# The constants of the delta stage, loaded on the attention stage's queue into tiles that live for the whole program

## The chip, the cores and the metric

The kernel runs on all 8 cores of one Trainium2 chip. Each core computes one of 8 sequences (512 rows of 256 channels) with the same weights, and no core waits for another. The metric is the time of the slowest core in microseconds (us). Each core has five engines that run in parallel and hand work on through semaphores: TensorE (PE, matrix products), VectorE (DVE), ScalarE (ACT), GpSimd (POOL) and SyncE (SP), which here issues nearly all DMA transfers. Each of them works strictly in the order of its own instructions; one that waits holds up all behind it.

## The reference, cut to what matters

The whole is a tower of layers: attention, a gated delta network, a mixture of experts, a long convolution and a low-rank network. The change concerns the border between the first two. Of the delta network this is computed (h is the normalised input, 512 x 256; 8 heads of 128):

```
q = l2norm(silu(h @ Wq));  k = l2norm(silu(h @ Wk));  v = silu(h @ Wv)
beta = sigmoid(h @ Wb)
g = -exp(A_log) * softplus(h @ Wa + dt_bias);   alpha = exp(g)
for each row t:
    S = S * alpha_t
    delta = (v_t - k_t S) * beta_t
    S = S + outer(k_t, delta)
    o_t = q_t S * scale
out = (rms_norm(o) * o_norm_w * silu(h @ Wg)) @ Wo
```

The loop is computed in blocks of 128 rows, with 128 x 128 masks (`upto`, `beyond`, `ones`, `past`) in place of the order of rows.

## The kernel before, in words

The program is a row of stages, each a block of its own: `attention_stage`, `delta_stage`, then experts, convolution and low-rank network. At the end of a block all engines of the core meet, so an instruction written in the delta stage can't be issued before the attention stage has ended on all engines. Within a stage the order on each engine is written out by hand.

**The end of attention.** SP fetches and stages the stacked queries and keys, loads `wout` and `bo` (lines 664 and 665), loads Wk and Wq of the delta stage into `room`, which exists for the whole program (`projections.load`, line 979, called twice), and then makes two hops of row sums through memory (lines 668 to 680): wait until ScalarE has copied a block of sums (`copied`), store, fetch in another layout, wait for DVE's reciprocal (line 803), store, fetch spread out. ScalarE issues eight small transfers of its own in this stage (negated row maxima, line 730). DVE ends with the first normalisation (`first_norm`), PE with the tables of the convolution's taps.

**The start of delta.** SP issues seven loads, all on one semaphore `weights_in`: `wab` (the gate weights Wb and Wa side by side, 256 x 16), `dtb` and `alog` (rows of 8 numbers, broadcast to 128 partitions), and four masks of 64 KB each. Then it stores the taps (8 transfers, line 471), loads Wg, waits for the taps to be stored, and loads Wv, `yinit` and `onw`. PE transposes the normalised rows (line 2082), makes six warm-up transposes (line 2085), waits for DVE's copies of them and for `weights_in` (all seven loads: `IN = 7 * 16`), and multiplies with `wab` (line 2091, 16 products). Then come the projections with Wk and Wq (line 1899), each weight cut in a high part (ScalarE, line 1345) and a low part (DVE, line 1245), and the transposes (line 1889). DVE copies the transposes (line 1802), cuts RT and Wk, waits for `weights_in`, computes the gate inputs from PE's product (line 1604), cuts Wq, writes the normalised rows and runs a chain of small operations for `g` and `Kn` (to line 1650). PE's cumulative products (line 2103) need `g`. ScalarE cuts Wk and Wq, waits for `weights_in` and computes `expa` (line 1513). POOL clears `Y` and `T64`. None of the tiles of the seven loads is written again.

What stands on the three waits is this:

```
pe.wait_ge(weights_in, IN)      # before the products with wab, line 2091
dve.wait_ge(weights_in, IN)     # before gate_inputs(), line 1604
act.wait_ge(weights_in, IN)     # before expa, line 1513
```

Of the kernel before, what the change touches and what calls it, by code (L numbers as in the profile page):

```python
# [7 lines left out]
F32 = mybir.dt.float32  # L8
F32R = mybir.dt.float32r
# [4 lines left out]
P = 128  # L14
# [6 lines left out]
ND = D // P  # L21
# [3 lines left out]
GH, DK = 8, 128  # L25
# [11 lines left out]
class Handoff:  # L37
# [4 lines left out]
    def __init__(self, ctx, nc, name, uses=("x",), depth=1):  # L42
        self.depth = depth
        self.full = ctx.enter_context(nc.semaphore(name + "_full"))
        self.free = ctx.enter_context(nc.semaphore(name + "_free"))
        self.at = {u: k for k, u in enumerate(uses)}
        self.n = len(self.at)
# [124 lines left out]
class TapTables:  # L172
# [58 lines left out]
    def load(self, eng, w):  # L231
        eng.dma_start(self.given[:, :], w["given"]).then_inc(self.params_in, 16)
# [286 lines left out]
            .then_inc(self.rooted, 1)  # L519


def attention_stage(nc, w, ident, minus_half, resid, projections, taps_room, spare_room, first_norm):

    PAIRS = NH // 2
    QUADS = NH // 4
# [12 lines left out]
    with ExitStack() as ctx:  # L538
# [89 lines left out]
        @block.sync  # L628
        def _(sp):
            x = w["x"][0].rearrange("(j p) d -> p j d", p=P)  # L630
            for k in range(2):
                some = slice(2 * k, 2 * k + 2)
                sp.dma_start(resid[:, some, :], x[:, some, :]).then_inc(x_in[k], 16)
            wqkvT = w["wqkvT"].rearrange("(c p) n -> p c n", p=P)
            sp.dma_start(wqkv[:, :, 0:D], wqkvT[:, :, 0:D]).then_inc(qk_in[0], 16)
            sp.dma_start(wqkv[:, :, D:2 * D], wqkvT[:, :, D:2 * D]).then_inc(qk_in[1], 16)
            sp.dma_start(wqkv[:, :, 2 * D:], wqkvT[:, :, 2 * D:]).then_inc(v_in, 16)
            sp.dma_start(bv[:, :], w["bv"].partition_broadcast(P)).then_inc(v_in, 16)

            sp.wait_ge(hi_done, 1)  # L640
            sp.wait_ge(zeros_done, 1)
            direct(sp, qstack, qk_hi, 0, (0, 1))
            sp.dma_start(staged[0, 0, 0], part(qk_hi, 0)).then_inc(staged_in[0], 16)
            sp.wait_ge(lo_done, 1)
            direct(sp, qstack, qk_lo, 0, (2,))
            sp.dma_start(staged[0, 0, 1], part(qk_hi, 0)).then_inc(staged_in[0], 16)
            sp.dma_start(staged[0, 0, 2], part(qk_lo, 0)).then_inc(staged_in[0], 16)
            sp.wait_ge(hi_done, 2)
            for slot in (0, 2):
                sp.dma_start(staged[0, 1, slot], part(qk_hi, 1)).then_inc(staged_in[0], 16)  # L650
            sp.wait_ge(lo_done, 2)
            sp.dma_start(staged[0, 1, 1], part(qk_lo, 1)).then_inc(staged_in[0], 16)
            sp.wait_ge(staged_in[0], 6 * 16)
            fetch(sp, 0, 1)
            sp.wait_ge(hi_done, 4)
            sp.wait_ge(lo_done, 4)
            for source, which, slot in ((qk_hi, 0, 0), (qk_hi, 0, 1), (qk_lo, 0, 2),
                                        (qk_hi, 1, 0), (qk_lo, 1, 1), (qk_hi, 1, 2)):
                sp.dma_start(staged[1, which, slot], part(source, 2 + which)).then_inc(staged_in[1], 16)
            sp.wait_ge(staged_in[1], 6 * 16)  # L660
            sp.wait_ge(shifted[0], 2 * 16)
            fetch(sp, 1, 0)
            sp.wait_ge(shifted[1], 2 * 16)
            sp.dma_start(wout[:, :, :], w["wout4"].rearrange("(g p) n -> p g n", p=P)).then_inc(late_in, 16)
            sp.dma_start(bo[:, :], w["bo"].partition_broadcast(P)).then_inc(late_in, 16)
            for n in range(2):
                projections.load(sp, w, n)
            for g in range(HOPS):
                sp.wait_ge(copied, g + 1)
                sp.dma_start(sums[0, g], held[g][HD:P:2 * HD, :]).then_inc(sums_out, 16)  # L670
                sp.wait_ge(sums_out, (g + 1) * 16)
                sp.dma_start(inverse[:, g, :], sums[0, g].rearrange("i (a t) -> (i a) t", a=P // QUADS))\
                  .then_inc(sums_in, 16)
                sp.wait_ge(inverted, g + 1)
                sp.dma_start(sums[1, g].rearrange("i (a t) -> (i a) t", a=P // QUADS), inverse[:, g, :])\
                  .then_inc(inverse_out, 16)
                sp.wait_ge(inverse_out, (g + 1) * 16)
                for i in range(QUADS):
                    sp.dma_start(spread[g][2 * HD * i:2 * HD * (i + 1), :],
                                 sums[1, g, i:i + 1, :].partition_broadcast(2 * HD)).then_inc(spread_in, 16)  # L680
# [298 lines left out]
        sp.dma_start(self.whole(n), w[self.NAMES[n]].rearrange("(c p) n -> p c n", p=P)).then_inc(self.loaded[n], 16)  # L979


class ExpertWeights:


# [66 lines left out]


def delta_stage(nc, w, ident, minus_half, resid, residual_norm, used, room, qkvg, wq_rooms, projections, experts,
                stored_taps, taps, first_norm):

# [11 lines left out]
    with ExitStack() as ctx:  # L1069
        def sb(name, shape, dt=F32):  # L1070
            return ctx.enter_context(nc.sbuf_tensor(name, shape, dt))

        def sem(name):
            return ctx.enter_context(nc.semaphore(name))

        with ExitStack() as early:
# [2 lines left out]
        ogT, hT = sb("ogT", [P, GH, P]), sb("hT", [P, GH, P])  # L1079
        wq_hi, wq_lo = ([tile[:, n % 2, :, :] for tile in (kq, vg) for n in range(2)]  # L1080
                        for kq, vg in zip((kq_hi, kq_lo), wq_rooms))
        wab, dtb, alog, expa = sb("wab", [P, ND, 2 * GH]), sb("dtb", [P, GH]), sb("alog", [P, GH]), sb("expa", [P, GH])
        onw = sb("onw", [P, 1])
        upto, beyond, ones = sb("upto", [P, P]), sb("beyond", [P, P]), sb("ones", [P, P])
        past, past_r, ident_r = sb("past", [P, P]), sb("past_r", [P, P], F32R), sb("ident_r", [P, P], F32R)
        yinit = sb("yinit", [P, P // 16, N32])

        mean, rs = first_norm.mean, first_norm.rs
# [103 lines left out]
        place = {use: i % 4 for i, use in enumerate(ring)}  # L1192
        tb = [Bank(ctx, nc, f"g_tri{k}", ring[k::4]) for k in range(4)]

        weights_in, masks_in = sem("g_weights_in"), sem("g_masks_in")
        late_in = [sem(f"g_late_in{k}") for k in range(3)]
        expa_done = sem("g_expa_done")
        hi_done = sem("g_hi_done")
# [48 lines left out]

        @block.sync
        def _(sp):
            for to, name in ((wab, "wab"),):  # L1250
                sp.dma_start(to[:, :, :], w[name].rearrange("(c p) n -> p c n", p=P)).then_inc(weights_in, 16)
            sp.dma_start(dtb[:, :], w["dtb"].partition_broadcast(P)).then_inc(weights_in, 16)
            sp.dma_start(alog[:, :], w["alog"].partition_broadcast(P)).then_inc(weights_in, 16)
            sp.dma_start(upto[:, :], w["upto"]).then_inc(weights_in, 16)
            sp.dma_start(beyond[:, :], w["beyond"]).then_inc(weights_in, 16)
            sp.dma_start(ones[:, :], w["ones"]).then_inc(weights_in, 16)
            sp.dma_start(past[:, :], w["past"]).then_inc(weights_in, 16)
            stored_taps.store(sp, taps)
            projections.load(sp, w, G_)
            stored_taps.wait(sp)  # L1260
# [1630 lines left out]
def tower(nc, w, out):  # L2891

    taps = nc.dram_tensor("taps", (S, D), F32).ap()
    with ExitStack() as ctx:
        def sb(name, shape, dt=F32):
            return ctx.enter_context(nc.sbuf_tensor(name, shape, dt))

        ident, minus_half = sb("ident", [P, P]), sb("minus_half", [P, NT, GH])
        resid = sb("resid", [P, NJ, D])

        room = sb("room", [P, 6, GH, DK])
        out_stored = ctx.enter_context(nc.semaphore("out_stored"))
        projections = Projections(ctx, nc, room)
        stored_taps, first_norm = StoredTaps(ctx, nc, room[:, 4]), FirstNorm(ctx, nc, room[:, 5])
        first_used, last_used = attention_stage(nc, w, ident, minus_half, resid, projections, room[:, 4],
                                                 room[:, 4:6], first_norm)
        norm = Norm(ctx, nc, minus_half)
        wq_rooms = [sb(name, [P, 2, ND, GD], F32R) for name in ("vg_hi", "vg_lo")]
        qkvg = sb("qkvg", [P, 4, GH, DK])
        expert_weights = ExpertWeights(ctx, nc, wq_rooms, qkvg)  # L2910
        delta_stage(nc, w, ident, minus_half, resid, norm, range(first_used, last_used + 1), room, qkvg, wq_rooms, projections, expert_weights,
                    stored_taps, taps, first_norm)
        expert_weights.rest(ctx, nc)
        spectrum = Spectrum(ctx, nc, room, qkvg[:, 3, :, :])
        last_weights = LowRankWeights(ctx, nc)
        experts_stage(nc, w, resid, ident, norm, expert_weights, spectrum,
                      last_weights, taps)
        convolution_stage(nc, resid, norm, spectrum, last_weights)
        low_rank_stage(nc, w, resid, ident, norm, last_weights, out, out_stored)
# [106 lines left out]
```

## Time and profile before

| | |
|---|---|
| time, median of 3 runs | 549.29 us (546.85 to 568.28) |
| profiled execution | 550.03 us, span of its slowest core (core 5) 548.2 us |
| spans of the eight cores | 534.6 to 548.2 us |
| PE busy, share of the span | 462.4 us, 84% |
| DVE busy | 311.0 us, 57% |
| ACT busy | 278.4 us, 51% |
| POOL busy | 213.6 us, 39% |
| DMA | 36.89 MB, mean 67 GB/s |

All times in a trace are counted from the core's first instruction. "Idle" of an engine is time between two of its instructions, and its releaser is what ended the wait. The clock that was granted to TensorE is given in shares of 2.4 GHz; 0.5 is the low level of 1.2 GHz.

### The profile page before, as it was taken

What the parts mean: (1) busy time and instruction counts of PE and PEld (TensorE: products, weight loads), DVE (VectorE), ACT (ScalarE), POOL (GpSimd) and SP (SyncE); (2) the same over time, 40 slices, a digit from 0 to 9 for tenths busy, and PEclk for the clock granted to TensorE, in tenths of its full rate; (3) what the DMA queues carried; (4) which work ended last, traced back from release to release, by engine and by line L of the source; (5) the groups of instructions that cost most, each with busy time, mean ns of one, the idle gap of its engine ahead of it and who ended that gap; (6) DMA issues with size and microseconds to landing.
All of it is one profiled execution on the core that took longest, in us unless ns stands there. A gap on an engine that the chain in (4) does not pass through costs nothing. (4 is left out here: it accounts for less than half of the span.)

```text
span 548.2 us, 7916 instructions; the slowest of 8 cores (534.6 to 548.2 us)
## 1 busy us (share of the span) xinstructions
PE 462.4 (84%) x2890; PEld 348.3 (64%) x2890; DVE 311.0 (57%) x750; ACT 278.4 (51%) x491; POOL 213.6 (39%) x157
## 2 busy tenths in 40 slices
PE   6846738899699795949989799879999999998977
PEld 4412213337577574737968688767788888896742
DVE  0773615336466789787768733644945555456511
ACT  1488587651746993555444334227555455441042
POOL 6299999970206101010010100276985553103400
PEclk8855957859579997898999989999999999998978
DMA  5476230100070122710300102006386131000001
GB/s 131 164 181 110 53 156 2 43 0 1 18 206 5 45 49 53 246 20 2 64 6 1 20 1 106 0 9 222 93 261 238 31 77 34 1 2 1 1 1 38
DMA packets 38477, 36.89 MB, mean 67 GB/s; under 512 B 22691, under 2 KB 29454, under 8 KB 38438
## 3 DMA queue, kind: packets, MB, share of 16 engines
q1 hardware_dynamic: 38070, 35.79, 23.1%
q10 hardware_dynamic: 368, 0.59, 0.4%
q8 instruction: 23, 0.38, 0.3%
q14 instruction: 16, 0.13, 0.1%
HBM read 30.67 MB, written 5.28 MB: 66 GB/s over the span
## 5 line engine op out<-in xcount | busy, mean ns | idle before, releaser
L810 DVE TENSOR_REDUCE maxima<-scores 128x2 f32<-128x1024 f32 x32 | 38.1, 1220 | 36.8 <-PE scores L864 36.8
L1321 POOL TENSOR_TENSOR ro<-osum,minus_half 128x8 f32<-128x8 f32 x4 | 6.5, 1636 | 129.5 <-DVE osum L1750 129.5
L739 ACT ACTIVATE probs<-scoresT 128x512 f32<-128x512 f32 x64 | 34.7, 595 | 16.5 <-PE scoresT L889 13.1
L889 PE MATMUL scoresT<-qstack,kstack 64*128 64x512 f32 x64 | 26.6, 640 | 19.0 <-ACT probs L739 14.3
L2437 DVE SCALAR_TENSOR_TENSOR pre<-m_ups,b,up 128x512 f32<-128x512 f32 (+1 forms) x27 | 20.1, 745 | 39.5 <-ACT up L2345 39.1
L2345 ACT ACTIVATE up<-m_ups,b 128x512 f32<-128x512 f32 (+1 forms) x27 | 18.5, 685 | 44.4 <-PE m_ups L2517 44.4
L889 PEld LDWEIGHTS scoresT<-qstack,kstack 64*128 64x128 f32 x64 | 12.4, 253 | 33.4 <-ACT probs L739 26.4
L1350 ACT ACTIVATE qkvg<-g_front 128x512 f32<-128x512 f32 x32 | 18.6, 598 | 25.0 <-PE g_front L1899 24.9
L864 PE MATMUL scores<-kstack,qstack 64*128 64x512 f32 x64 | 20.5, 635 | 11.3 <-DVE maxima L810 5.5
L1686 DVE TENSOR_TENSOR ytmp<-yrow,mblk 128x60 f32<-128x60 f32 (+24 forms) x124 | 26.3, 212 | 5.0 <-DMA mblk<-g_blocks 0.3
L1687 DVE TENSOR_TENSOR yrow<-yrow,ytmp 128x60 f32<-128x60 f32 (+24 forms) x124 | 26.2, 211 | 4.3
L899 PE MATMUL heads<-probs,vones 128*32 128x256 f32 x256 | 28.1, 527 | 0.0
L1317 POOL TENSOR_TENSOR rk<-norm,minus_half 128x8 f32<-128x8 f32 x4 | 6.6, 1639 | 53.1 <-DVE norm L1639 53.1
L2424 DVE TENSOR_TENSOR m_hT_lo<-pre,m_hT_hi 128x512 fp32r<-128x512 f32 (+1 forms) x27 | 23.1, 856 | 7.3 <-ACT pre L2331 7.3
L2511 PE MATMUL m_ups<-m_XT_hi,vg_hi 128*128 128x512 f32 (+1 forms) x60 | 24.1, 402 | 1.5 <-DVE pre L2437 0.8
L864 PEld LDWEIGHTS scores<-kstack,qstack 64*128 64x128 f32 x64 | 7.8, 240 | 26.7 <-DVE maxima L810 15.1
L2511 PE MATMUL m_ups<-m_XT_hi,vg_lo 128*128 128x512 f32 (+1 forms) x60 | 23.6, 393 | 0.0
L2285 POOL TENSOR_TENSOR m_rest_lo<-w,m_rest_hi 128x512 fp32r<-128x512 f32 (+1 forms) x12 | 12.9, 1095 | 23.8 <-ACT m_rest_hi L2339 23.8
L1025 POOL TENSOR_TENSOR vg_lo<-qkvg,vg_hi 128x352 fp32r<-128x352 f32 x20 | 20.7, 1063 | 0.4
L2495 PE MATMUL m_outs<-m_rest_hi,m_hT_hi 128*128 128x256 f32 (+1 forms) x72 | 20.5, 284 | 0.0
L2495 PE MATMUL m_outs<-m_rest_hi,m_hT_lo 128*128 128x256 f32 (+1 forms) x72 | 20.3, 282 | 0.0
L2495 PE MATMUL m_outs<-m_rest_lo,m_hT_hi 128*128 128x256 f32 (+1 forms) x72 | 20.1, 280 | 0.0
(404 smaller groups left out, 1341.8 us busy)
## 6 DMA issues: line engine op xcount, KB each, us to landing
qkvg<-in_w SPq DMA_DIRECT2D x9, 704.0 KB, 6.5
w<-in_w2a SPq DMA_DIRECT2D x9, 256.0 KB
staged<-qk_hi SPq DMA_DIRECT2D x8, 256.0 KB, 5.5
mblk<-g_blocks SPq DMA_DIRECT2D x16, 128.0 KB, 2.7
inv<-in_inv SPq DMA_DIRECT2D x1, 2048.0 KB, 13.3
staged<-qk_lo SPq DMA_DIRECT2D x4, 256.0 KB, 5.5
room<-in_Wk SPq DMA_DIRECT2D x1, 1024.0 KB, 7.1
room<-in_Wq SPq DMA_DIRECT2D x1, 1024.0 KB, 9.1
```

Source lines behind the costliest of these rows:

```text
L739: act.activation(probs[:, n % RING, i, :], scoresT[:, i % 2, :], ACT.Exp, scale=0.25)\
L810: dve.tensor_reduce(maxima[:, t, 2 * p:2 * p + 2], scores[:, 2 * (u % 2):2 * (u % 2) + 2, :], AXX, ALU.max).then_inc(score_free, 1)
L864: mm = pe.matmul(scores[:, 2 * (u % 2) + j, :], qstack[rows, p, t * P:(t + 1) * P], kstack[rows, p, :], start=True, stop=True)
L889: pe.matmul(scoresT[:, i % 2, :], kstack[rows, p, t * P:(t + 1) * P], qstack[rows, p, :], start=True, stop=True).then_inc(scoreT_full, 1)
L899: mm = pe.matmul(heads[32 * i:32 * i + 32, g % 2, cols], vones[:, t, 4 * g + i, :], probs[:, n % RING, i, cols], start=(t == 0 and half == ...
L1025: ins = pool.tensor_tensor(self.lo[e % self.RING][:, i, c, :], self.whole[e % 2][:, i, c, :], self.hi[e % self.RING][:, i, c, :].bitcast(F ...
L1686: inv(dve, dve.tensor_tensor(ytmp[:, 0:r, 0:n], known, coupling, ALU.mult))
L1687: inv(dve, dve.tensor_tensor(yrow[:, 0:r, j + 1:], yrow[:, 0:r, j + 1:], ytmp[:, 0:r, 0:n], ALU.subtract))
L2424: dve.tensor_tensor(hT_lo[0:s, e % 2, m, :], pre[0:s, k, :], hT_hi[0:s, e % 2, m, :].bitcast(F32), ALU.subtract).then_inc(hid_done, 1)
L2437: dve.scalar_tensor_tensor(out=pre[0:s, k, :], in0=ups[0:s, k, 1, :], scalar=b13[0:s, e, 1, m:m + 1], in1=up[0:s, k, :], op0=ALU.add, op1= ...
L2495: mm = pe.matmul(outs[:, k, j // 2, (j % 2) * D:(j % 2 + 1) * D], a[0:rows, k, m, j * P:(j + 1) * P], b[0:rows, m, :], start=(m == 0 and i ...
L2511: pe.matmul(ups[0:s, k, i, :], a[e % weights.RING][:, i, c, cols], XT_hi[:, c, :], start=(c == 0 and a is weights.hi), stop=False)
```

## The change

A new class `DeltaMasks` holds the seven tiles and their semaphore. It is made before the attention stage and lives for the whole program (2240 bytes of each partition). Its `load` issues the same seven transfers in the same order; it is called on SP in the attention stage, behind the loads of Wk and Wq and ahead of the hops. In the delta stage the tiles are names for those of `DeltaMasks`, and SP begins with the stores of the taps. The three waits are unchanged.

```diff
@@ attention_stage, SP @@
             for n in range(2):
                 projections.load(sp, w, n)
+            delta_masks.load(sp, w)
             for g in range(HOPS):
                 sp.wait_ge(copied, g + 1)
@@ new class @@
+class DeltaMasks:
+    def __init__(self, ctx, nc):
+        def sb(name, shape):
+            return ctx.enter_context(nc.sbuf_tensor(name, shape, F32))
+
+        self.wab, self.dtb, self.alog = sb("wab", [P, ND, 2 * GH]), sb("dtb", [P, GH]), sb("alog", [P, GH])
+        self.masks = {name: sb(name, [P, P]) for name in ("upto", "beyond", "ones", "past")}
+        self.loaded = ctx.enter_context(nc.semaphore("g_weights_in"))
+
+    def load(self, sp, w):
+        sp.dma_start(self.wab[:, :, :], w["wab"].rearrange("(c p) n -> p c n", p=P)).then_inc(self.loaded, 16)
+        for name, tile in (("dtb", self.dtb), ("alog", self.alog)):
+            sp.dma_start(tile[:, :], w[name].partition_broadcast(P)).then_inc(self.loaded, 16)
+        for name, tile in self.masks.items():
+            sp.dma_start(tile[:, :], w[name]).then_inc(self.loaded, 16)
@@ delta_stage @@
-        wab, dtb, alog, expa = sb("wab", [P, ND, 2 * GH]), sb("dtb", [P, GH]), sb("alog", [P, GH]), sb("expa", [P, GH])
+        wab, dtb, alog, expa = delta_masks.wab, delta_masks.dtb, delta_masks.alog, sb("expa", [P, GH])
-        upto, beyond, ones = sb("upto", [P, P]), sb("beyond", [P, P]), sb("ones", [P, P])
-        past, past_r, ident_r = sb("past", [P, P]), sb("past_r", [P, P], F32R), sb("ident_r", [P, P], F32R)
+        upto, beyond, ones, past = (delta_masks.masks[n] for n in ("upto", "beyond", "ones", "past"))
+        past_r, ident_r = sb("past_r", [P, P], F32R), sb("ident_r", [P, P], F32R)
-        weights_in, masks_in = sem("g_weights_in"), sem("g_masks_in")
+        weights_in, masks_in = delta_masks.loaded, sem("g_masks_in")
@@ delta_stage, SP @@
-            for to, name in ((wab, "wab"),):
-                sp.dma_start(to[:, :, :], w[name].rearrange("(c p) n -> p c n", p=P)).then_inc(weights_in, 16)
-            sp.dma_start(dtb[:, :], w["dtb"].partition_broadcast(P)).then_inc(weights_in, 16)
-            sp.dma_start(alog[:, :], w["alog"].partition_broadcast(P)).then_inc(weights_in, 16)
-            sp.dma_start(upto[:, :], w["upto"]).then_inc(weights_in, 16)
-            sp.dma_start(beyond[:, :], w["beyond"]).then_inc(weights_in, 16)
-            sp.dma_start(ones[:, :], w["ones"]).then_inc(weights_in, 16)
-            sp.dma_start(past[:, :], w["past"]).then_inc(weights_in, 16)
             stored_taps.store(sp, taps)
             projections.load(sp, w, G_)
```

## Rows read from the trace of the kernel before

**Rows 1.** Comparison of the cores: span and mean granted TensorE clock.

```profile
core 2: 544.2 us, clock 0.895
core 3: 542.1 us, clock 0.882
...
core 5: 548.2 us, clock 0.882
```

**Rows 2.** Waits, core 5, 143:170: who waited for whom, us, times, longest.

```profile
PE g_state L2091 <- DMA past<-in_past: 4.5, 1, 4.5
...
ACT expa L1513 <- DMA past<-in_past: 0.6, 1, 0.6
```

**Rows 3.** Timeline of SP's queue, core 5: start us, us, engine, line, operation.

```profile
65.31 0.47 SPq L979 DMA_DIRECT2D room<-in_Wq  x1
81.14 0.61 SPq L670 DMA_DIRECT2D sums<-wqkv  x1
...
144.03 0.40 SPq L1251 DMA_DIRECT2D wab<-in_wab  x1
...
146.87 0.43 SPq L1257 DMA_DIRECT2D past<-in_past  x1
147.34 6.23 SPq L471 DMA_DIRECT2D taps<-room  x8
...
155.14 0.38 SPq L979 DMA_DIRECT2D room<-in_Wv  x1
```

**Rows 4.** Waits of SP's queue over the whole span, core 5.

```profile
SPq L675 <- DVE inverse L803: 14.3, 2, 12.2
```

**Rows 5.** Timeline of PE, core 5, 144:170; idle time before and its releaser in brackets.

```profile
144.07 1.94 PE L2082 MATMUL g_front<-ident,room 128*128 128x128 f32 x8 [1.48 <-PEq L538]
145.81 1.49 PE L2085 MATMUL g_tri<-ident 128*128 128x128 f32 x6
151.79 3.56 PE L2091 MATMUL g_state<-wab,gu 128*128 128x16 f32 x16 [4.50 <-DMA past<-in_past]
155.20 1.20 PE L1899 MATMUL g_front<-kq_hi,RT_hi 128*128 128x512 f32 x2
...
159.31 0.63 PE L1899 MATMUL g_front<-kq_hi,RT_lo 128*128 128x512 f32 x2
...
165.23 1.03 PE L1889 MATMUL g_tri<-ident,qkvg 128*128 128x128 f32 x8
167.37 1.09 PE L1889 MATMUL g_tri<-ident,Kn 128*128 128x128 f32 x8 [1.10 <-DVE Kn L1650]
168.30 0.31 PE L2103 MATMUL g_state<-g,upto 128*128 128x32 f32 x2
```

**Rows 6.** Timeline of DVE, core 5, 144:156.

```profile
146.05 1.29 DVE L1802 COPY gu<-g_front 128x512 f32<-128x512 f32 x2 [5.20 <-PE g_front L2082]
...
148.59 2.35 DVE L1245 TENSOR_TENSOR kq_lo<-room,kq_hi 128x1024 fp32r<-128x1024 f32 x2
155.47 0.19 DVE L1604 TENSOR_TENSOR t<-g_state,dtb 128x32 f32<-128x32 f32 x1 [4.53 <-PE g_state L2091]
```

**Rows 7.** DVE's gate inputs (line 1604) on cores 0, 2, 3 and 4.

```profile
149.34 0.19 DVE L1604 TENSOR_TENSOR t<-g_state,dtb 128x32 f32<-128x32 f32 x1 [3.00 <-PE g_state L2091]
...
147.90 0.19 DVE L1604 TENSOR_TENSOR t<-g_state,dtb 128x32 f32<-128x32 f32 x1 [0.66 <-PE g_state L2091]
...
146.59 0.19 DVE L1604 TENSOR_TENSOR t<-g_state,dtb 128x32 f32<-128x32 f32 x1 [1.71 <-PE g_state L2091]
...
141.82 0.19 DVE L1604 TENSOR_TENSOR t<-g_state,dtb 128x32 f32<-128x32 f32 x1
```

**Rows 8.** Timeline of PE, core 4: the cumulative products.

```profile
154.65 0.31 PE L2103 MATMUL g_state<-g,upto 128*128 128x32 f32 x2
```

**Rows 9.** Timeline of ScalarE, core 5: the cut of Wv.

```profile
179.24 1.90 ACT L1345 ACTIVATE vg_hi<-room 128x2048 fp32r<-128x2048 f32 x1
```

More of the change, by code:

```diff
@@ L519, in pool_root, with attention_stage @@
             .then_inc(self.rooted, 1)
-def attention_stage(nc, w, ident, minus_half, resid, projections, taps_room, spare_room, first_norm):
+def attention_stage(nc, w, ident, minus_half, resid, projections, taps_room, spare_room, first_norm, delta_masks):
     PAIRS = NH // 2
@@ L1053, in delta_stage @@
 def delta_stage(nc, w, ident, minus_half, resid, residual_norm, used, room, qkvg, wq_rooms, projections, experts,
-                stored_taps, taps, first_norm):
+                stored_taps, taps, first_norm, delta_masks):
     HG = 4
@@ L2903, in tower @@
         projections = Projections(ctx, nc, room)
+        delta_masks = DeltaMasks(ctx, nc)
         stored_taps, first_norm = StoredTaps(ctx, nc, room[:, 4]), FirstNorm(ctx, nc, room[:, 5])
         first_used, last_used = attention_stage(nc, w, ident, minus_half, resid, projections, room[:, 4],
-                                                 room[:, 4:6], first_norm)
+                                                 room[:, 4:6], first_norm, delta_masks)
         norm = Norm(ctx, nc, minus_half)
@@ L2911, in tower @@
         delta_stage(nc, w, ident, minus_half, resid, norm, range(first_used, last_used + 1), room, qkvg, wq_rooms, projections, expert_weights,
-                    stored_taps, taps, first_norm)
+                    stored_taps, taps, first_norm, delta_masks)
         expert_weights.rest(ctx, nc)
```

## The prediction

> **What bounds the kernel now.** The first view is the comparison of cores. The time is that of the slowest core, core 5 with a span of 548.2 us; cores 2 and 3 come next with 544.2 and 542.1 [rows 1]. The profiled execution took 550.03 us, so 1.8 us lie around the span; the median of the three runs shown is 549.29, 0.7 below it. In such a kernel a saving counts only as far as it is made on the core that ends last, and only until another core is the last one.
>
> Then I read the place of the change: the start of the delta stage. The table of waits shows TensorE (PE) idle for 4.5 us until the load of `past` has landed (the last of the seven, all on one semaphore), and VectorE (DVE) idle for 4.5 us behind PE's gate products [rows 2]. The queue of SyncE (SP) tells why: the seven loads stand behind the end of the attention stage and leave only at 144.03 to 147.34, at once followed by the stores of the taps [rows 3]. `past` is issued at 146.87 and releases PE at 151.79, 4.9 us later.
>
> **The seven loads go to attention's queue.** They move to a point behind the load of Wq, which core 5 issues at 65.31 [rows 3]. Seven issues there cost what they cost here, 147.34 - 144.03 = 3.31 us of SP, so SP is through at about 65.8 + 3.3 = 69.1 us. What is queued behind them is the first hop of the row sums at 81.14, which waits for ScalarE; 12 us lie between, and I cost this at nothing. They carry some 280 KB (four masks of 64 KB, wab 16 KB, two rows of 4 KB). Their reader comes 75 us later, so they have landed. SP's is the only queue they are moved past: none is issued by ScalarE or POOL, before or after.
>
> If those 12 us were gone, each further microsecond would delay the hop; behind it SP waited for DVE's reciprocal for up to 12.2 us [rows 4], a reserve of about the same size. So the cost in attention is 0, with 0 as the lower end, too, since nothing in attention gets less to do. For the upper end I take the whole gain, as the second rival.
>
> **At the start of the delta stage** three things change.
>
> First, PE. Its warm-up transposes begin at 145.81 and end near 147.3; DVE's copies of RT, for which PE waits next, end at 146.05 + 1.29 = 147.34 [rows 5, 6]. Without the weights PE can start its 16 gate products at 147.4 and not at 151.79. They took 3.56 us, at the low clock, and so would end at about 151.0.
>
> Second, what is late next. DVE is busy cutting Wk until 148.59 + 2.35 = 150.94 [rows 6], so the gate inputs on DVE (line 1604) can't come before that, whatever PE does. Before, DVE took them 0.12 us after PE's end. New start: 151.0 + 0.1 = 151.1, where it was 155.47 [rows 6]. **The gain is 4.4 us.** The bounds are near: 4.5 if PE's products run at the high clock and DVE alone sets the time (0.15 us more), and 4.0 if some other latency of the landing was in it. ScalarE waited 0.6 us for the same semaphore [rows 2], less than DVE gains, so it is ready too.
>
> Third, does the gain live on? From line 1604 PE's cumulative products (line 2103) follow after 168.30 - 155.47 = 12.83 us [rows 5, 6]. On core 4 DVE had no idle time before line 1604, so it already ran as the changed kernel would: there it is 154.65 - 141.82 = 12.83 us [rows 7, 8]. The distance is set by DVE's own chain of small operations and doesn't depend on when the weights came. PE waited 1.10 us for DVE's `Kn` even on core 5 [rows 5]. So the whole 4.4 us goes through to line 2103, and from there on the stage is one chain of handoffs without a clock of its own.
>
> **SP's other work** moves by 3.31 us: the stores of the taps begin at 144.03, and Wg and Wv follow at about 150.3 and 151.8, where Wv was at 155.14. Wv is first read by ScalarE at 179.24 with no idle time before it [rows 3, 9]; with the chain 4.4 us earlier it is wanted at 174.8, some 23 us after its issue. I cost it at nothing; had this cover been thin, 1.1 us (4.4 - 3.3) would come back as a wait. The same tiles of constants, moved to other addresses, are read by the same instructions: no row prices an address, so I take 0 and let the half microsecond above cover it on both sides.
>
> **The sum against the profiled execution.** Core 5: 548.2 - 4.4 = 543.8. The other cores gain less: the idle time of DVE before line 1604 is 3.00 us on core 0, 0.66 on core 2, 1.71 on core 3 and none on core 4 [rows 7]; cores 1, 6 and 7 repeat this with 0.2 to 1.9. Core 2 would end at 544.2 - 0.6 = 543.6. So core 5 and core 2 end together, and the time is 543.8 + 1.8 = **545.6 us**. Why core 5 waited longest can be read too: it came last to this point (its line 1604 stands at 155.47, those of the others at 141.8 to 149.3), when the others were fetching Wg and Wv. A late core is both likely to be the slowest and hit the most. I don't take off the 0.7 us by which the median is lower, as core 2 stands in the way of more.
>
> **Rivals.**
>
> *The last core isn't the one that waited.* Which core ends last depends on the clock that it was granted: from line 1604 to its end core 5 needs 392.7 us, core 2 396.3, core 3 395.5 [rows 1, 6, 7]. If a core such as 2 or 3 is last, the change is worth 0.6 to 1.7 us, and the median of 549.29 becomes 547.6 to 548.7; call it 548. Against it: in the one execution that I can see the late core was the last. For it: core 2 was but 4 us behind. Chance 0.24.
>
> *It is given back in attention.* The masks' packets would run beside the transfers of attention and make the hops or the negated maxima late by as much as is won: 550.0, no change. The rows give two reserves of some 12 us [rows 3, 4], so 0.06. By the Trainium skill ("DMA: Bandwidth & Descriptors", section "Issuing engines are not separate DMA queues") transfers of all issuing engines run on the same 16 DMA engines and interleave, which is what would let SP's masks slow ScalarE's small transfers. No row here shows such a delay around 70 us.
>
> *TensorE's clock becomes the bound, and it is slower.* On core 5 the first five pairs of matmuls of K's projection took 159.31 - 155.20 = 4.11 us (0.82 each, at the low clock of 1.2 GHz but for the last), the 13 after them 165.23 - 159.31 = 5.92 (0.46 each, at the high one) [rows 5]. If the rise failed to come within these projections once PE starts earlier, 13 pairs would cost 13 x 0.36 = 4.7 us more and the 16 transposes behind them about 1.8 (8 took 1.94 in the stage's first line, at the low clock, and 1.09 here). 6.5 less the 1.10 us that PE waited is 5.4 [rows 5]: 545.6 + 5.4 = 551.0, slower than before by 1. It decides once the rise comes over 4.1 + 1.1 / 0.45 = 6.5 us after the first pair. Against it: the first pair keeps its place against DVE's line 1604 (0.3 us before it), and the rises of all eight cores lie 3.0 to 4.4 us behind the first pair. Chance 0.06.
>
> *The clock rises earlier and gives more.* Without the idle time PE could be at the high clock from its first pair on: 5 x 0.36 = 1.8 us, and 543.8 in all. The equal 12.83 us of cores 4 and 5 speak against it, as DVE sets that distance: chance 0.02. The Trainium skill ("TensorE: Matmul & The Clock Gate", section "HAM oscillation — how this bites in real kernels") says that idle gaps of the engine bring the clock down, and so is for this case; in these rows the clock was low before the gap already (eight transposes in 1.94 us).
>
> *It doesn't do what it says.* The seven loads wait for nothing and have 75 us; the end of PE's idle time would stay where it is only if `past` weren't its reason. Core 4, where DVE had no idle time at all, excludes this but for 0.01.
>
> **The numbers.** Forecast 0.61 (545.6, own range 543 to 547.5), and the rivals in their order 0.24, 0.06, 0.06, 0.02 and 0.01. The range runs from 542.4 (the fastest run shown, 546.85, less the full 4.4) to 549.5, which takes in the first rival with a little room for the draw of the runs and leaves out most of the others. What a measurement of this kernel can tell from no change is about 2%, or 11 us. No case here comes near: the largest wait that the change can remove is 4.5 us. Faster by over 2%: 0.02, slower: 0.02, within: 0.96.
>
> **What would show it.** In the changed profile: DVE's line 1604 stands 6.9 to 7.1 us after PE's first transpose of the stage on every core (before: 6.9 to 11.4); no idle time of PE on `past`; line 2103 still 12.83 us after line 1604; SP's hop of the row sums still released by ScalarE and not by its own queue; the first store of the taps at once at the stage's start. I am wrong if line 2103 follows later than 12.9 us (the third rival), if the attention stage ends later on all cores (the second), or if the eight cores gain as said and the time stays (the first).

## The result and the profile after

The changed kernel takes 545.13 us (median of 11 runs, 543.45 to 547.44), the kernel before 549.40 in the same rounds. The ratio is 0.9939 with a 95% interval of 0.9916 to 0.9963: 3.4 us less, between 2.0 and 4.6, so clear of no change and well under 2%. The forecast was 545.6. The profiled execution took 544.95 us. In some executions of any of these kernels the cores of one die run longer at a lower granted clock; the ratios, and the means of spans below, leave these executions out, while the medians, 4.3 us apart, are those of all runs.

The slowest core is now core 2. The class moved all line numbers: the transposes are at line 2094 (2082 before), the gate products at 2103, DVE's gate inputs at 1616, the cumulative products at 2115, the projections at 1911. The comparison of cores of the changed kernel:

```profile
core 1: 534.5 us, clock 0.898
core 2: 543.1 us, clock 0.884
core 3: 532.6 us, clock 0.913
core 4: 542.7 us, clock 0.880
...
core 7: 541.3 us, clock 0.889
```

PE's timeline on core 2, to be laid beside [rows 5] (start, duration, engine, line; idle time before it and its releaser in brackets):

```profile
141.20 1.94 PE L2094 MATMUL g_front<-ident,room 128*128 128x128 f32 x8 [1.46 <-PEq L538]
142.93 1.49 PE L2097 MATMUL g_tri<-ident 128*128 128x128 f32 x6
144.59 3.57 PE L2103 MATMUL g_state<-wab,gu 128*128 128x16 f32 x16 [0.18 <-DVE gu L1814]
148.00 1.20 PE L1911 MATMUL g_front<-kq_hi,RT_hi 128*128 128x512 f32 x2
...
154.03 0.62 PE L1911 MATMUL g_front<-kq_lo,RT_hi 128*128 128x512 f32 x2
...
159.15 1.04 PE L1901 MATMUL g_tri<-ident,qkvg 128*128 128x128 f32 x8
160.17 1.09 PE L1901 MATMUL g_tri<-ident,Kn 128*128 128x128 f32 x8
161.10 0.31 PE L2115 MATMUL g_state<-g,upto 128*128 128x32 f32 x2
```

The 4.50 us in front of the gate products have become 0.18, and what releases them is DVE's copy. DVE's timeline on the same core, beside [rows 6]:

```profile
143.17 1.29 DVE L1814 COPY gu<-g_front 128x512 f32<-128x512 f32 x2 [4.84 <-PE g_front L2094]
...
145.71 2.35 DVE L1265 TENSOR_TENSOR kq_lo<-room,kq_hi 128x1024 fp32r<-128x1024 f32 x2
148.27 0.19 DVE L1616 TENSOR_TENSOR t<-g_state,dtb 128x32 f32<-128x32 f32 x1 [0.21 <-PE g_state L2103]
```

The gate inputs stand 148.27 - 141.20 = 7.07 us after the stage's first transpose, where it was 11.40 on core 5 before. On the eight cores this distance is 7.07 or 7.08 (four cores), 6.78 (three, with PE's products at the high clock for most or all of the time) and 6.10 (one, where the transposes, too, were at the high clock). Its mean over the cores fell from 8.59 to 6.84, by 1.75. (In e0_after, the same kernel again, it is 6.97.) From there to the cumulative products it is 161.10 - 148.27 = 12.83 us, as before, and 12.81 to 12.83 on all cores.

Behind that point a part of the gain is given back. DVE's copy of `yinit` comes later in its list. It stood 183.45 - 155.47 = 27.98 us after the gate inputs on core 5 before, and stands 177.05 - 148.27 = 28.78 us after them on core 2 now. On the way to it DVE waits longer for ScalarE's squares. First core 5 before, then core 2 now:

```profile
169.21 1.22 DVE L1636 TENSOR_REDUCE norm<-sq 128x8 f32<-128x1024 f32 x1 [0.56 <-ACT sq L1358]
183.45 0.29 DVE L1677 COPY yrow<-yinit 128x256 f32<-128x256 f32 x1
...
163.13 1.22 DVE L1648 TENSOR_REDUCE norm<-sq 128x8 f32<-128x1024 f32 x1 [1.68 <-ACT sq L1370]
177.05 0.28 DVE L1689 COPY yrow<-yinit 128x256 f32<-128x256 f32 x1
```

On the eight cores this distance was 27.98 to 28.00 us before; now it is 28.00 to 29.67, 28.64 on average. The part on why the prediction was right comes back to it.

SP's queue on core 2, beside [rows 3]:

```profile
66.47 0.47 SPq L980 DMA_DIRECT2D room<-in_Wq  x1
66.98 0.47 SPq L995 DMA_DIRECT2D wab<-in_wab  x1
...
71.60 1.20 SPq L999 DMA_DIRECT2D past<-in_past  x1
80.21 0.61 SPq L671 DMA_DIRECT2D sums<-wqkv  x1
...
141.15 5.33 SPq L471 DMA_DIRECT2D taps<-room  x8
...
148.03 0.40 SPq L980 DMA_DIRECT2D room<-in_Wv  x1
```

And its waits over the whole span:

```profile
SPq L676 <- DVE inverse L804: 14.3, 2, 11.9
SPq L671 <- ACT wqkv L760: 8.5, 2, 7.4
```

The first hop is still released by ScalarE, after 7.4 us of waiting, and the wait for DVE's reciprocal is 11.9 us long (12.2 before [rows 4]). The seven issues behind 2 MB of weights took more than I had reckoned, from 66.98 to 72.80, and the hop didn't feel it.

### The profile page after: what moved, and what is told of

It reads as the page before. It is cut to its first block and busy times, and to the rows that moved or that the text cites. A ratio compares the mean times of both kernels' runs of the same rounds, so it can differ in the third digit from the quotient of the medians.

```text
span 543.1 us, 7916 instructions; the slowest of 8 cores (532.6 to 543.1 us)
## 1 busy us (share of the span) xinstructions
PE 466.8 (86%) x2890; PEld 351.3 (65%) x2890; DVE 311.7 (57%) x750; ACT 278.7 (51%) x491; POOL 213.6 (39%) x157
## 5 line engine op out<-in xcount | busy, mean ns | idle before, releaser
L740 ACT ACTIVATE probs<-scoresT 128x512 f32<-128x512 f32 x64 | 34.7, 595 | 16.1 <-PE scoresT L890 12.7
L890 PEld LDWEIGHTS scoresT<-qstack,kstack 64*128 64x128 f32 x64 | 12.4, 249 | 30.9 <-ACT probs L740 23.9
## 6 DMA issues: line engine op xcount, KB each, us to landing
inv<-in_inv SPq DMA_DIRECT2D x1, 2048.0 KB, 12.8
```

The lines of the kernel that those rows point to most:

```text
L740: act.activation(probs[:, n % RING, i, :], scoresT[:, i % 2, :], ACT.Exp, scale=0.25)\
L890: pe.matmul(scoresT[:, i % 2, :], kstack[rows, p, t * P:(t + 1) * P], qstack[rows, p, :], start=True, stop=True).then_inc(scoreT_full, 1)
```

## The experiments

The question they had to settle is what the gain consists of. Theory W: it is the wait at the start of the delta stage, and nothing else. Its rivals: the other work of SP (taps, Wg and Wv leave 3.3 us earlier, with less traffic beside them), or the new addresses. A second question came up with the result: why the time fell by 3.4 us when the stage's start became shorter by only 1.75 on the average core.

Each kernel was timed in five rounds beside the kernel before. e1 to e4 shared a median of 548.92 us for it, and e0, e5, e6 and e7 one of 549.36.

**e0_after**, the changed kernel again.

> The changed kernel itself, as the measure for the others of this set. Theory W: 545.1, 3 to 4 us under the kernel before. What is looked at besides: the mean over the eight cores' spans should gain less (about 1.7, the mean wait that is gone) than the slowest core, if the wait fell mostly on cores that are late.

Measured: 546.09 us, ratio 0.9940 (0.9917 to 0.9963). The mean of all the cores' spans is 539.6 us here and 540.6 for the kernel before, 1.0 less; the mean of the slowest core's span is 543.9 against 547.3, 3.4 less. So the change gives the slowest core some three times what it gives the average one. Expected was 1.7 for the average; 0.7 us of that isn't seen at the end (e1, e2 and e5, with the wait away too, give 0.8 to 1.1).

**e1_split**, the wait removed by another means: the loads stay, the semaphores are split.

> The kernel before, with the seven loads where they were, but on three semaphores: PE waits ahead of its gate products for wab alone, DVE for the two rows of 8, and the four masks are waited for only ahead of their own readers. Nothing is loaded earlier. Theory W (the whole gain is the wait of PE and DVE at the start of the delta stage): wab lands about 3.7 us after 144.03, that is 0.3 us after PE could start, so DVE's gate inputs stand at 6.8 to 7.4 us after PE's first transpose on every core, and the time is that of the changed kernel within 1 us: 545 to 546. Rival S (the gain comes from SP's queue: taps, Wg and Wv leave 3.3 us earlier): 549.4, no gain, as SP's list is unchanged.

```diff
-            sp.dma_start(dtb[:, :], w["dtb"].partition_broadcast(P)).then_inc(weights_in, 16)
+            sp.dma_start(dtb[:, :], w["dtb"].partition_broadcast(P)).then_inc(late_in[0], 16)
...
-            sp.dma_start(past[:, :], w["past"]).then_inc(weights_in, 16)
+            sp.dma_start(past[:, :], w["past"]).then_inc(late_in[1], 16)
...
-        IN = 7 * 16
+        IN = 16
...
+            act.wait_ge(late_in[1], 4 * 16)
             act.activation(past_r[:, :], past[:, :], ACT.Copy).then_inc(masks_cut, 1)
```

(`late_in[0]` and `late_in[1]` are semaphores of the stage that are used again much later; the later waits on them count accordingly. DVE's wait before the gate inputs is on `late_in[0]`, and PE and DVE wait on `late_in[1]` before they first read a mask.) PE and DVE on core 2:

```profile
143.69 1.94 PE L2084 MATMUL g_front<-ident,room 128*128 128x128 f32 x8 [1.47 <-PEq L538]
147.10 3.57 PE L2093 MATMUL g_state<-wab,gu 128*128 128x16 f32 x16 [0.18 <-DVE gu L1804]
...
150.77 0.19 DVE L1605 TENSOR_TENSOR t<-g_state,dtb 128x32 f32<-128x32 f32 x1 [0.21 <-PE g_state L2093]
```

Measured: 545.94 us, ratio 0.9930 (0.9910 to 0.9949). The distance is 7.08 us on core 2 and 6.78 to 7.08 on all cores, although SP's list is that of before and nothing is loaded earlier. All of the gain is there (0.9930 against 0.9940 in e0_after): S falls, W stands.

**e2_traffic**, the wait away and the loads back.

> The changed kernel, and SP issues the same seven loads a second time at the start of the delta stage, into tiles that nothing reads; nobody waits for them until 60 us later. So the wait stays away, and SP's 3.3 us and the traffic are back. Theory W: 545 to 546, DVE's gate inputs at 6.8 to 7.1 us after PE's first transpose. Rival S (SP's earlier taps, Wg and Wv, or the missing traffic): 549 to 550.

```diff
+            sp.dma_start(again_wab[:, :, :], w["wab"].rearrange("(c p) n -> p c n", p=P)).then_inc(late_in[0], 16)
+            for name in ("dtb", "alog"):
+                sp.dma_start(again_rows[name][:, :], w[name].partition_broadcast(P)).then_inc(late_in[0], 16)
+            for name, spare in (("upto", X2[:, 0:P]), ("beyond", X2[:, P:]), ("ones", MT[:, 0, :]), ("past", MT[:, 1, :])):
+                sp.dma_start(spare, w[name]).then_inc(late_in[0], 16)
             stored_taps.store(sp, taps)
```

Measured: 546.43 us, ratio 0.9928 (0.9895 to 0.9960), the gate inputs at 6.09 to 7.07 us on all cores. Expected was 545 to 546 for the median, but the ratio is that of the changed kernel. SP's 3.3 us and the 280 KB at this place cost nothing that shows.

**e3_late**, the wait made longer.

> The kernel before, with the seven loads moved behind the stores of the taps in SP's queue, which take 5.2 to 6.2 us of issue. The wait is made longer on every core by 5.2 to 6.2 us, on core 4, where there was none, by about 5. Theory W with full carry (each microsecond at line 1604 is one at the end): 549.4 + 5.5 = 554.9, within 554 to 556.5. Rival C (part of a wait here is made good later in the stage, by engines that wait less behind it): under 553. Line 2103 still 12.8 us after line 1604.

```diff
+            stored_taps.store(sp, taps)
             for to, name in ((wab, "wab"),):
...
-            stored_taps.store(sp, taps)
             projections.load(sp, w, G_)
```

Measured: 556.31 us, ratio 1.0139 (1.0113 to 1.0164), 7.6 us more and not 5.5. DVE's gate inputs on core 5, which began the stage at 139.46, and on core 3, which began it at 143.25:

```profile
153.95 0.19 DVE L1604 TENSOR_TENSOR t<-g_state,dtb 128x32 f32<-128x32 f32 x1 [7.62 <-PE g_state L2091]
...
161.48 0.19 DVE L1604 TENSOR_TENSOR t<-g_state,dtb 128x32 f32<-128x32 f32 x1 [11.37 <-PE g_state L2091]
```

Line 2103 follows after 12.8 us on every core. The mean distance from PE's first transpose to the gate inputs is 15.82 us where it was 8.59, 7.2 more; the mean of all spans is 8.3 us longer and that of the slowest core 8.7. So the wait is carried to the end at least in full, and C falls.

556.31 lies within the stated range, but above the 554.9 worked out. What was mis-sized is the wait on every core, not on the late ones alone. `past` is issued 5.5 to 5.6 us later, as expected. But it also lands later after its issue, 2.4 to 3.3 us on five cores and 4.7, 5.1 and 6.1 on the three that began last (before: 1.9 to 3.2, and 4.8 on core 5). And the gate products ran at the low clock on all eight cores, where before three cores had the high one. The late cores still wait longest: 10.1 to 11.4 us on the three that began after 142 us, 7.6 to 8.5 on the five that began before 141.5.

**e4_tiles**, the tiles alone.

> The changed kernel with its tiles that live for the whole program, but loaded at the start of the delta stage as before. Only addresses differ from the kernel before. Theory W: 549.4, no gain. Rival A (the other addresses of all later tiles cost or save something): off by over 1 us on either side.

```diff
             for n in range(2):
                 projections.load(sp, w, n)
-            delta_masks.load(sp, w)
...
         def _(sp):
+            delta_masks.load(sp, w)
             stored_taps.store(sp, taps)
```

Measured: 549.11 us, ratio 1.0004 (0.9974 to 1.0034). The addresses cost nothing that shows; the interval leaves room for 1.4 us less or 1.9 more, and not for the 3.4 of the change. DVE's gate inputs on core 4 (the stage begun at 135.02), 7 (145.01) and 5 (144.13):

```profile
143.93 0.19 DVE L1616 TENSOR_TENSOR t<-g_state,dtb 128x32 f32<-128x32 f32 x1 [2.05 <-PE g_state L2103]
...
155.14 0.19 DVE L1616 TENSOR_TENSOR t<-g_state,dtb 128x32 f32<-128x32 f32 x1 [3.27 <-PE g_state L2103]
...
155.26 0.19 DVE L1616 TENSOR_TENSOR t<-g_state,dtb 128x32 f32<-128x32 f32 x1 [4.26 <-PE g_state L2103]
```

This is a second look at the wait of before: 0.3 to 2.3 us on the six cores that came first, 3.3 and 4.3 on the two that came last. It doesn't grow evenly with lateness: the third to last, begun at 143.62, waited 1.90, and before the change core 0, begun at 139.48, waited 3.00 [rows 7].

**e5_hops**, the loads at another place of attention.

> The changed kernel with the seven loads behind the second hop of the row sums, at the end of SP's list in attention (about 108 us), where no other transfer runs. Theory: attention pays nothing for them at either place, so 545 to 546 and the same as the changed kernel within 1 us. Rival G (at their place of the change they delay attention a little, unseen): this one is faster by 1 us or more.

```diff
-            delta_masks.load(sp, w)
             for g in range(HOPS):
...
                     sp.dma_start(spread[g][2 * HD * i:2 * HD * (i + 1), :],
                                  sums[1, g, i:i + 1, :].partition_broadcast(2 * HD)).then_inc(spread_in, 16)
+            delta_masks.load(sp, w)
```

Measured: 546.27 us, ratio 0.9939 (0.9911 to 0.9967), where e0_after has 0.9940. Attention pays nothing that shows at either place. The intervals, some 1.5 us to either side, don't exclude G's 1 us by themselves; but e1_split, with nothing loaded in attention, is no more than 0.5 us better, and the delta stage begins no later with the loads in attention (138.2 to 140.1 us, the mean of the eight cores in the five executions with them) than without (139.1 to 140.7, in five). My second rival, which gave all back, falls.

**e6_pool**, the next link of DVE's chain moved to an idle engine.

> The changed kernel, and the four normalised rows that VectorE writes at the start of the delta stage (1.38 us in its chain from the gate inputs to the cumulative products) are written by GpSimd, which is idle there; VectorE waits for them only in its first middle part. Theory D (DVE's chain sets the 12.82 us): the distance falls to 11.4 to 11.8, as PE's idle time before the transposes of Kn was 1.1 to 1.8, and the time to about 544. Rival P (another chain, over PE's projections or ScalarE's squares, is as long): the distance stays above 12.3 and the time at 545.

```diff
             pool.memset(T64[:, :, :], 0.0).then_inc(zeros_done, 1)
+            for j in range(NT):
+                ins = pool.tensor_scalar(Xn[:, j, :], resid[:, j, :], mean[:, j:j + 1], rs[:, 0, j:j + 1],
+                                         ALU.subtract, ALU.mult)
+            ins.then_inc(zeros_done, 1)
...
-            normed_rows()
```

Measured: 545.37 us, ratio 0.9935 (0.9913 to 0.9957), not to be told from the changed kernel. Core 1's timeline shows where the 1.38 us went:

```profile
145.46 8.89 POOL L1338 TENSOR_SCALAR norm_x<-resid,first_mean,first_rs 128x256 f32<-128x256 f32 x4
...
147.75 2.55 DVE L1265 TENSOR_TENSOR kq_lo<-room,kq_hi 128x1024 fp32r<-128x1024 f32 x2
...
157.06 1.22 DVE L1652 TENSOR_REDUCE norm<-sq 128x8 f32<-128x1024 f32 x1 [1.00 <-ACT sq L1374]
```

DVE now waits 1.00 us for ScalarE's squares, and ScalarE, ahead of these, 1.63 us for PE's projections. The distance is 12.4 to 12.7 us on the six cores where PE's clock rose 5.0 to 6.1 us after the first pair, and 11.5 and 11.4 on the two where it rose after 2.7 and 4.0. Both theories hold, each for its cores: D while the clock rises early, P while it rises late, and the late ones are the more. The time of 544 that D promised isn't shown.

**e7_hold**, the other cores' fetches held back.

> The kernel before, with one wait more on SP: Wg and Wv are fetched only once PE has made the first half of K's first projection, some 12 us after the stage's start, still 15 us ahead of their reader. Theory N (a core that is late waits longer because the other cores are then fetching Wg and Wv): now no other core fetches them within the first 12 us, all cores wait like the early ones, DVE's idle time before the gate inputs is at most 2.1 us on every core, and the slowest core gains, 546.5 to 548. Rival O (the late core's longer wait comes from its own transfers, the stores of the taps behind the masks, or from chance): late cores still wait 3 to 4.5 us, and the time stays at 549.

```diff
             stored_taps.store(sp, taps)
+            fb[0].wait_full(sp, ("proj", K_, 0, 0))
             projections.load(sp, w, G_)
```

Measured: 548.93 us, ratio 0.9988 (0.9961 to 1.0015). The gate inputs on core 4 (begun at 143.03) and core 5 (144.01):

```profile
151.89 0.19 DVE L1605 TENSOR_TENSOR t<-g_state,dtb 128x32 f32<-128x32 f32 x1 [1.99 <-PE g_state L2092]
...
153.44 0.19 DVE L1605 TENSOR_TENSOR t<-g_state,dtb 128x32 f32<-128x32 f32 x1 [2.56 <-PE g_state L2092]
```

A core that begins at 144.0 had waited 4.53 us before [rows 6] and 4.26 in e4_tiles, and waits 2.56 now; the others wait 0.4 to 2.3. `past` lands 2.8 us after its issue and not 4.8 or 4.5. This is what N says of the wait, though with 2.6 where it said at most 2.1.

The expectation had one thing wrong: each core holds its fetches back from its own start, so that the early cores can still meet the late one. Core 5 issues `past` at 146.81; cores 7 and 6 issue their Wg here, so two cores were fetching beside it, where it had been six before:

```profile
146.85 0.39 SPq L979 DMA_DIRECT2D RU<-in_Wg  x1
...
148.62 0.38 SPq L979 DMA_DIRECT2D RU<-in_Wg  x1
```

In the time N is not shown: 0.7 us less, between 2.1 less and 0.8 more, where N wanted 1.4 to 2.9. So the other cores' fetches of Wg and Wv are the likely cause of the late core's longer wait. That rests on one core of one profiled execution; chance is not excluded, and the median doesn't show it.

## Why the prediction was right, and where it wasn't

*The wait ends and PE starts at DVE's copies.* Right: idle 0.18 us on seven of the cores of the changed kernel and 0.91 on the one with fast transposes, released by DVE's `gu`. e1 and e2 show that removing this wait gives the whole gain. The rival that it doesn't do what it says falls with it.

*What is late next, 6.9 to 7.1 us after the first transpose.* Right in kind: PE's gate products and DVE's cut of Wk end within 0.2 us of each other. Four cores stand inside the stated band; where PE had the high clock it was 6.78 or 6.10, a little better than the lower end that I gave.

*The gain goes through to line 2103 and to the end.* Right as far as line 2103: 12.81 to 12.83 us on all cores, and in e3_late a longer wait reached the end in full. From there to the end I had no proof but that the stage is one chain, and for a shorter wait this was too much. On the average core only 1.0 of 1.75 us is found at the end, and the result's last distance shows where most of the rest went: to DVE's copy of `yinit` it grew by 0.66 us on average. It goes with the clock and not with the wait. In e7_hold the wait was still there, and the first pair at full speed came 6.07 us after the first pair on core 0 and 5.96 on core 5; on these two the distance is 28.63 (the row below) and 28.52, on the other six, where the clock rose after 3.3 to 4.3, it is 27.97 to 28.00.

```profile
177.02 0.28 DVE L1678 COPY yrow<-yinit 128x256 f32<-128x256 f32 x1
```

In the profiled executions (e6_pool, with its other chain, left out) it is 28.5 to 28.9 on each of the 18 cores where the clock rose after 5.9 to 6.1 us. On cores 5 and 6 of the changed kernel (29.67) the clock rose in time but was down again behind line 2115: the granted clock is 0.68 from 154.70 to 160.00 on core 5, where core 5 of the kernel before has 1.00 from 168.30 to 173.50.

*Attention pays nothing.* Right as far as e1_split and e5_hops can tell. The term for SP's issues was mis-sized: 3.31 us reckoned, 5.8 measured on core 2, where one issue behind the 2 MB took 1.35 us. In e5_hops, where only small transfers stand ahead of them, the same seven take 3.3 us on every core. The reserve of 12 us covered it: 7.4 were left on core 2, and never less than 6.3 in the profiled executions.

*The size, 4.4 us.* This was read from one core of one execution, and it is the upper end of what late cores waited in the executions seen (4.5, 4.3, 3.3). The ratio gives 3.4 (2.0 to 4.6), so this term was 1.0 us too large; the 0.8 us that core 2 gives back behind line 2115 are of that size. That 545.6 came within 0.5 us of 545.13 is in part luck: the execution from which the 4.4 was taken lay 0.6 above the median of 549.40, which made up for most of it. The reading that carried the forecast was that the core which arrives last waits longest, so that the gain falls on the core that counts. The averages in e0_after agree (3.4 against 1.0), and e3_late and e4_tiles show the longer waits on the last cores again; e7_hold, the one run that shortened mainly the late core's wait, doesn't show it in the time, so this part is argued and not shown. With the mean distance alone one would have said 1.75 us, 548.3 against the profiled execution. The rival that the last core isn't the one that waited, 0.6 to 1.7 us, lies outside the interval.

*The rivals of the clock.* The step that failed stands here: I took it that the rise would keep its 3.0 to 4.4 us behind the first pair (3.3 to 4.4, read core by core), because the pair keeps its place against DVE. It didn't. On core 2 the first pair at full speed comes 154.03 - 148.00 = 6.03 us after the first, on core 7 5.95, and in the other executions without the wait 4.9 to 6.1 on most cores. The turning point that I had worked out, 6.5 us, was nearly reached: the 1.10 us that PE had waited for `Kn` [rows 5] are gone in the profile after (159.15 and 160.17 follow each other without idle time), and the distance is still 12.83. So at line 2115 this rival missed by half a microsecond, and I had given it 0.06. Behind it, where I had set no sign, it did cost: the 0.5 to 0.9 us told above, on the cores with the latest rise. e6_pool agrees from the other side: once DVE's chain is shorter, the distance to the cumulative products goes with PE's late clock. The other rival, that the clock is high from the first pair and gives more, happened on core 3 of the changed kernel (first pair at full speed after 0.55 us), and the distance is 12.82 there as well.

*No change clear of 2%*: right, the largest wait that could go was 4.5 us.

## What to carry to other kernels

Where several cores run side by side and the slowest counts, read a wait on every core and beside it when that core arrived: a wait on memory that grows with lateness is worth more than its mean. A load that stands first in a stage can be moved ahead of the stage, but here it did as well to give the first reader a semaphore of its own, without a byte of memory: it waited for six transfers that it didn't read. And a reserve of an engine that isn't the bound (here 1.1 us of PE) should be looked at again after the change, and the distances followed further than the first meeting point: the reserve just held there, and 28 us on 0.66 us of the gain was gone.

## What the runs showed of the hardware

A 64 KB load on one core landed 1.9 to 3.2 us after its issue on the cores that began the stage early (before, e4_tiles), and 4.8, 4.5 and 3.5 us on those that began it last, while other cores were fetching 2 MB each. In e3_late it was 2.4 to 3.3 us on five cores and 4.7 to 6.1 on the last three. With most of those fetches held back (e7_hold) it was 2.8 at most.

An issue on SP's queue took 0.43 to 0.47 us behind small transfers alone (e5_hops) and 0.43 to 3.17 us behind 2 MB of the core's own loads; seven took 3.3 us against 4.9 to 7.4.

When the delta stage began, TensorE's clock was at its low level on 74 of the 80 cores of the ten profiled executions: the first eight transposes took 1.94 us there, against 1.06 to 1.24 on the other six. (On core 2 of the changed kernel the granted clock is 0.84 from 130 to 140 us and 0.50 from 141.20 to 148.00, with PE busy for most of both.) The time from the first wide matmul to the first pair at 2.4 GHz was 3.3 to 4.4 us on 21 of the 24 cores where PE had been idle for 1.6 to 4.5 us before the gate products (before, e4, e7), and 5.1 to 6.1 on the other three. Where PE had gone on nearly without a pause (48 cores) it was 4.9 to 6.1 us on 34, 3.9 to 4.4 on 8, 2.7 on one and 0.5 on five, of which all but one fell back to the low level for some pairs. After 7.6 to 11.4 us of idle time (e3_late) it was anything from 2.7 to 6.0. Less idle time ahead did not bring the rise forward.

GpSimd took 2.2 to 2.4 us for one subtraction and multiplication of 128x256 with a value for each partition (8.89 to 9.41 us for four) that VectorE does in 0.35. VectorE's cut of Wk took 2.55 us beside it instead of 2.35 on six cores, and 2.35 on the other two.
